# Self attention of a decoder layer: maxima negated by the reduction itself, scale in the rotation tables

## The edit

The reduction that takes the maxima now writes them negated, straight into the tile that ScalarE reads as its bias, and the multiplication behind it is gone. The scale of the scores, 1/4, is split into two factors of 1/2 that are multiplied into the cosine and sine tables once, ahead of the first rotation, so that queries and keys each carry one. The exponentials have a scale of 1. Where VectorE subtracted the maxima, it adds the negated ones, after a wait for the reduction that wrote them. The wait for `a1.tr` in that branch gets an alternative for the first three steps, none of which reaches the branch.

```diff
-SCALE1, SCALE2 = D1 ** -0.5, D2 ** -0.5
+HALF_SCALE1, SCALE2 = D1 ** -0.25, D2 ** -0.5
...
                                 t = nc.scalar.activation(s1[n % 3][:, c, g, :], SC[c][:, g * T:(g + 1) * T], ACT.Exp,
-                                                         bias=shift[:, n % 2, c, g:g + 1], scale=SCALE1,
+                                                         bias=shift[:, n % 2, c, g:g + 1], scale=1.0,
...
-                            nc.scalar.activation(o, o, ACT.Exp, scale=SCALE1).then_inc(a1.exp, 1)
+                            nc.scalar.activation(o, o, ACT.Exp, scale=1.0).then_inc(a1.exp, 1)
...
             dve.wait_ge(const_ld, 16)
+            did(ts(const[:, C_COS:C_KM], const[:, C_COS:C_KM], HALF_SCALE1, None, ALU.mult), trig)
+            settled(trig)
             for n in range(NROPE):
                 rotate1(0, n)
...
                     dve.wait_ge(a1.score, 2 * n + c + 1)
-                    did(nc.vector.tensor_reduce(mx[:, n % 2, c, :], sc[c], AX.X, ALU.max), a1.s_self)
-                    settled(a1.s_self)
-                    ts(shift[:, n % 2, c, :], mx[:, n % 2, c, :], -SCALE1, None, ALU.mult).then_inc(a1.shifted, 1)
+                    nc.vector.tensor_reduce(shift[:, n % 2, c, :], sc[c], AX.X, ALU.max, negate=True).then_inc(a1.shifted, 1)
...
                 if n < B and shifted_by_act(n) == 1:
-                    dve.wait_ge(a1.tr, 2 * (n - 3) + 2)
-                    tt(s1[n % 3][:, 1, :, :], sc[1], bcast(mx[:, n % 2, 1, :], T, 2), ALU.subtract).then_inc(a1.score_free, 1)
+                    if n >= 3:
+                        dve.wait_ge(a1.tr, 2 * (n - 3) + 2)
+                    else:
+                        dve.wait_ge(wo_lo, 4)
+                    dve.wait_ge(a1.shifted, 2 * n + 2)
+                    tt(s1[n % 3][:, 1, :, :], sc[1], bcast(shift[:, n % 2, 1, :], T, 2), ALU.add).then_inc(a1.score_free, 1)
```

More of the change, by code:

```diff
@@ L206, in build @@
         pos_self, row_T, table = sem("pos_self"), sem("row_T"), sem("table")
-        cap_self = sem("cap_self")
+        cap_self, trig = sem("cap_self"), sem("trig")
         q_norm, q_self, q_round, q_int, q_T, q_Tc, q_mm, q_w, with_bias, scaled = (
```

## What the kernel has to compute

```python
def attn(resid, Wq, Wk, Wv, Wo):           # resid = layernorm(x), (16, 64, 512)
    q = (resid @ Wq) -> (B, 32 heads, T, 16)
    k, v = (resid @ Wk), (resid @ Wv) -> (B, 8 heads, T, 16)
    q = q * cos + rotate_half(q) * sin      # tables of 64 positions
    k = k * cos + rotate_half(k) * sin
    att = einsum(q, k) / sqrt(16)           # each key head serves 4 query heads
    att = where(causal, att, -inf)
    ctx = einsum(softmax(att), v)
    return ctx @ Wo

x = x + attn(layernorm(x), Wq, Wk, Wv, Wo)
x = x + xattn(layernorm(x), ctx, ctx, pos, mask, ...)   # 32 heads of 128, 8 key heads
x = x + ffn(layernorm(x), qweight, wscale, bias)        # int8 activations and weights
```

## Where the time went without the edit

| what | value |
|---|---|
| time, three runs | 854.26 us median (853.38 to 854.91) |
| span of the profiled execution | 853.1 us |
| busy over the span | PE 749.6 us (88%), DVE 687.9 us (81%), ACT 375.6 us (44%), POOL 460.3 us (54%) |
| chain that ended last | PE 55%, DVE 28%, issue 14%, DMA 1%, POOL 1% |
| busy from 80 to 110 us | PE 25.97 of 30.00, DVE 25.41, ACT 19.88, POOL 15.52 |
| busy from 140 to 170 us | PE 21.40 of 30.00, DVE 24.83, ACT 16.71, POOL 19.27 |

### Its profile

How to read it: one execution, slowest core, us unless ns; L and a number is a source line. 1 busy time by engine, 2 the same in 40 slices (tenths; PEclk the granted TensorE clock), 3 DMA queues, 4 the chain that set the end, 5 groups by cost and what they waited for, 6 DMA issues and landing times.

```text
span 853.1 us, 14312 instructions
## 1 busy us (share of the span) xinstructions
PE 749.6 (88%) x5024; PEld 618.8 (73%) x5024; DVE 687.9 (81%) x1115; ACT 375.6 (44%) x998; POOL 460.3 (54%) x422
## 2 busy tenths in 40 slices
PE   5769897667689999999999999999989998999693
PEld 5648795556577787878778787877878787787571
DVE  6797898896987869687786968778696877869897
ACT  4577695544335234343523434352343434334332
POOL 4863555653657356354735635473564547354245
PEclk9889999789989999999999999999999999999886
DMA  8000000004030201201020120102012010000002
GB/s 303 2 0 2 1 1 13 19 19 151 10 136 4 73 2 49 74 0 49 0 74 0 49 74 0 49 0 74 0 49 74 0 49 6 7 0 25 1 3 96
DMA packets 9518, 32.80 MB, mean 38 GB/s; under 512 B 1296, under 2 KB 1424, under 8 KB 7056
## 3 DMA queue, kind: packets, MB, share of 16 engines
q1 hardware_dynamic: 9104, 31.37, 10.4%
q0 software_dynamic: 384, 1.05, 0.4%
HBM read 30.32 MB, written 2.10 MB: 38 GB/s over the span
## 4 chain that ended last, share of the span: by engine, by line
PE 55%; DVE 28%; issue 14%; DMA 1%; POOL 1%; ACT 0%; DVEq 0%; SPq 0%; POOLq 0%
PE bank L324 16%; PE bank L326 15%; PE bank L325 15%; PE bank L520 5%; DVE rope_s_sb L1252 4%; DVE rope_s_sb L1251 4%; DVE pT2l_sb L1386 1%; DVE mx_sb L1294 1%; DVE pT1l_sb L1326 1%; DVE rot_sb L1248 1%; DVE stat_sb L1159 1%; DVE xn_sb L1168 1%; DMA wq_raw_sb<-wq 1%; DVE vdl_sb L1262 1%; PE bank L439 1%
## 5 line engine op out<-in xcount | busy, mean ns | idle before, releaser
L324 PE MATMUL bank<-xTh_sb,wqh_sb 128*128 128x512 f32 (+1 forms) x320 | 123.3, 385 | 2.8 <-DVE rope_s_sb L1252 2.5
L325 PE MATMUL bank<-xTl_sb,wqh_sb 128*128 128x512 f32 (+1 forms) x320 | 121.2, 379 | 0.0
L326 PE MATMUL bank<-xTh_sb,wql_sb 128*128 128x512 f32 (+1 forms) x320 | 121.1, 379 | 0.0
L324 PE MATMUL bank<-woh_sb,o2h_sb 128*128 128x512 f32 x256 | 103.7, 405 | 2.6 <-DVE o2l_sb L1268 2.6
L325 PE MATMUL bank<-wol_sb,o2h_sb 128*128 128x512 f32 x256 | 101.4, 396 | 0.0
L326 PE MATMUL bank<-woh_sb,o2l_sb 128*128 128x512 f32 x256 | 101.2, 395 | 0.0
L651 ACT ACTIVATE q2h_sb<-rot_sb 128x512 bf16<-128x512 f32 x64 | 40.4, 631 | 137.3 <-DVE rot_sb L1255 137.3
L1255 DVE TENSOR_TENSOR rot_sb<-rot_sb,rope_s_sb 128x512 f32<-128x512 f32 x80 | 85.6, 1070 | 3.4
L1075 POOL TENSOR_TENSOR s_sb<-s_sb,rs_sb 128x512 f32<-128x512 f32 x30 | 30.7, 1046 | 94.0 <-DVE rs_sb L1382 94.0
L943 POOL TENSOR_TENSOR wol_sb<-wo_raw_sb,woh_sb 128x512 fp32r<-128x512 f32 x36 | 46.2, 1319 | 53.9 <-ACT woh_sb L651 53.9
L324 PEld LDWEIGHTS bank<-xTh_sb,wqh_sb 128*128 128x128 f32 x320 | 61.8, 193 | 14.7 <-DVE rope_s_sb L1252 2.2
(11 more groups left out here) (219 smaller groups left out, 2420.3 us busy)
## 6 DMA issues: line engine op xcount, KB each, us to landing
wq_raw_sb<-wq SPq DMA_DIRECT2D x9, 1024.0 KB, 7.4
wo_raw_sb<-wo SPq DMA_DIRECT2D x8, 1024.0 KB, 4.8
wv_raw_sb<-wv SPq DMA_DIRECT2D x9, 256.0 KB, 2.7
wk_raw_sb<-wk SPq DMA_DIRECT2D x9, 256.0 KB, 3.4
x_sb<-x SPq DMA_DIRECT2D x8, 256.0 KB, 7.2
wq_raw_sb<-ctxT SPq DMA_DIRECT2D x2, 1024.0 KB, 5.1
out<-x_sb SPq DMA_DIRECT2D x8, 256.0 KB, 2.0
s_sb<-mask SPq DMA_DIRECT2D x4, 128.0 KB, 4.7
```

The lines of the kernel that those rows point to most:

```text
L324: nc.tensor.matmul(o, lhs[0], rhs[0], start=first, stop=False)
L325: nc.tensor.matmul(o, lhs[0], rhs[1], start=False, stop=False)
L326: return nc.tensor.matmul(o, lhs[1], rhs[0], start=False, stop=last)
```

## A guess before measuring

The prediction took self attention's chain to run mostly through VectorE, with TensorE limiting the gain. A third of 27 us back, about -9, plus 0.4 us added gave about -8.5 us: 845.8 us, range 839 to 851.5.

## Measured

Run time went down by 1.5%.

The changed kernel takes 842.36 us (median of four runs, 838.79 to 843.23) against 854.09 us for the kernel before on the same chip (853.38 to 854.91): 11.7 us less, a ratio of 0.985 with a 95% interval of 0.983 to 0.987. The profiled execution has a span of 841.1 us, 12.0 us less than before.

What follows compares the result with a forecast made beforehand.

Steps and rivals of the forecast that it cites:

- waits behind GpSimd: Self attention: small VectorE multiplications of maxima held until GpSimd's run ends, 26.1 - 30 x 0.17 = 21 us.
- only part would come back: Self attention: of 27 us, about 9 us return, since later SBUF-only instructions may be held instead and TensorE limits the gain.
- three kinds it named: Later SBUF-only instructions in self attention that may be held instead: value blocks, adds of the rotation, normalization; no separate size.
- The write and the reread: Between each maximum and its shift in self attention, about 0.2 us lost per pair, 30 x 0.2 = 6 us.
- a third of 27 us: Share of the self-attention holds, write and reread taken to come back: about 9 us.
- The limit by TensorE: Middle of self attention: TensorE, 26 of 30 us busy, limits what is gained there; no separate size.
- The added work: Before the first rotation: one 128-column multiplication with its own wait, 0.4 us on the path; also seven waits for maxima.
- seven new waits for the maxima: Self attention: waits for the maxima that the shift's wait held before; no separate size given.
- The rival: Holds pass whole to next SBUF-only instruction, 0.2 us pieces vanish, new multiplication held a microsecond: about 855.3 us; no separate chance.

Runs made afterwards that it cites:

- less work for GpSimd: The kernel before with GpSimd's second key-block instruction left out from the third sequence on, VectorE's code unchanged: 846.71 us against 854.98 us for the kernel before.

## Looking back

### Why the prediction was right, and where its terms were off

**The main cause.** The 32 small multiplications cost so much because they were held while GpSimd worked, and VectorE's queue stood still with them. They are listed at 27.0 us in the kernel before, and at their bare 0.17 us they would have taken 5.4 us. Replaced by a reduction of the same 128x8 tile, which is listed at 161 ns and never held, the kernel took 843.7 us, about as the changed one (842.36 us); with the multiplication put back in that place it took 856.39 us; with the multiplication added to the changed kernel and its result unused, 854.53 us. The kernel before took 854.09 us beside the changed one and 854.98 us in the batch of the experiments.

**The holds and where they lie.** The prediction read from one instruction of 4.45 us, ending as GpSimd's run ended, that about 21 us of the listed time were waits behind GpSimd. This held: all 22 multiplications over 0.3 us end with a GpSimd instruction. But the gain doesn't follow the single holds: of 12.3 us in the profiled executions 4.9 us came in step 13, with its hold of 4.45 us, but 0.04 us in step 12, with its hold of 2.63 us. Steps 7 and 11, without a hold over 1.07 us, brought 4.5 us; there the granted clock of TensorE was 0.83 and 0.81 before and 1.00 after.

**That the holds move on.** The prediction said that only part would come back, as later instructions that touch only SBUF would be held instead. Two of the three kinds it named were: the value blocks grew from 12.5 to 23.9 us and the adds of the rotation from 6.9 to 7.4 us. The third, the normalization, did not (7.3 us before, 6.7 us after). Of 27.0 - 5.4 = 21.6 us, 11.9 us were thus paid again. Step 13 shows why it is not all of them: VectorE now does its subtractions from PSUM while GpSimd works, and the wait shrank from 4.3 to 2.6 us. Whether a wait also costs less in the later place was not shown. Together the multiplications and these three kinds took 15.7 us less of VectorE's time, and the profiled execution became 12.0 us shorter.

**The write and the reread.** Some 6 us were put down to issue and reread, and counted with the holds. This was too much. With the small instruction kept in a form that isn't held, the kernel stood at a ratio of 0.986 to before, against 0.985 without it, which is about 1 us and not clear of nothing. In the profiled executions of the two, self attention was 3.3 us longer with it (199.97 against 196.64 us at its last normalization).

**The size.** The share that comes back was taken too small: a third of 27 us (21 of holds and 6 of issue and reread), so 9 us. The measured gain is 11.7 us, and with 0.36 us of added work on the way it was about 12.1 us, or 0.45 of the 27 us. Most of it belongs to the holds, about half of their 21.6 us. Nothing in the prediction's sum stood for TensorE's clock, and that may be part of what raised the share: from 30 us to the end of the stage the granted clock rose from 0.88 to 0.93, and the same 824 recorded matmuls were busy for 134.1 us instead of 140.2 us. The third was taken without a row behind it. It came as near as it did partly by luck, as the 6 us that were mostly not there made up for some of what the share lacked. The limit by TensorE was taken too hard: it may explain why only 5.0 us had come back by step 11, but the four longest holds, 13.0 of the 27.0 us, lie in steps 12 to 15, where TensorE had room (28.05 us busy of 40.00 from 130 to 170 us in the kernel before).

**The added work.** The multiplication of the tables was put at 0.4 us on the path. It took 0.22 us, and the first maximum of step 0 came 0.36 us later (31.21 against 30.85 us). It wasn't held. The seven new waits for the maxima left VectorE idle for about 0.7 us in all, ahead of the additions.

**The rival.** That the holds pass whole to the next such instruction, at 855.3 us, didn't happen: about half of them passed. With a multiplication added to the changed kernel, its result unused, the holds directly behind the maxima were there again (25.9 us listed, and 12.5 us for the value blocks), and the whole gain was gone.

### What to carry to other kernels

When a tiny VectorE instruction is listed at many times its shortest duration, compare its end with GpSimd's timeline. If the ends coincide, the form of the instruction matters more than its size: take one that GpSimd doesn't hold (here a reduction), or fold it into an instruction that reads PSUM. To place it behind the work that others wait for may also help, which was not tried. Compare the granted clock and the mean length of the matmuls before and after, too. Expect part of the hold to turn up again at the next instruction that is subject to it.

### What the runs showed of the hardware that was not expected

A held instruction isn't always let in at the next seam. The shift of 4.45 us began at 154.30 us and passed the seams at 154.67, 155.67 and 156.67 us; it ran only when GpSimd had nothing left, at 158.70 us. The shift at 146.54 us of the same kernel waited only for one instruction and ended at 147.11 us, at the seam between GpSimd's two multiplications. The Trainium skill, page "SBUF — State Buffer", section "SBUF: two separate sides", says that the ports are locked for the whole of one instruction; the trace shows holds across several, and what decides between the two was not tried.

TensorE's busy time in self attention fell, though its program is the same. Busy time from 30 us to the end of the stage (stretch, its length, busy time and instructions of PE, PEld, DVE, ACT and POOL, granted clock, DMA share, GB/s), first of the kernel before:

```profile
30.00:208.94 178.94, 140.17 (x824) 120.17 (x823) 151.44 (x290) 115.19 (x537) 103.09 (x107) 0.88 0.06 19
```

and of the kernel after:

```profile
30.00:196.64 166.64, 134.05 (x824) 114.72 (x823) 137.15 (x258) 114.28 (x537) 103.51 (x107) 0.93 0.06 20
```

With the same count of matmuls in the trace it went from 140.2 to 134.1 us, and the granted clock from 0.88 to 0.93, where 1.0 is the level of 2.4 GHz. Over the same part of the program the clock was 0.89 in both other kernels with a held multiplication, 0.92 in that with the small reduction, and 0.93 in that with less work for GpSimd. So in these profiled executions, one of each kernel, the clock of the stage is higher where VectorE and GpSimd hold TensorE up less. The mean over the whole execution doesn't tell them apart: it is 0.949 to 0.956 in the four executions with the small reduction and 0.944 to 0.960 in the 19 of the kernel before. So part of the 11.7 us came as faster matmuls; how much, and whether the shorter waits are what raised the clock, was not separated.
